# A recommendation tower on one core: turns, the last layer 2 and the first one-hot blocks change places

**Trace summary.** The page is one execution under the profiler, slowest core; times in us unless marked ns, Lnnn a source line. Parts: engine busy times, 40 slices in busy tenths (PEclk is TensorE's granted clock), DMA queues, the critical chain, the costliest instruction groups (busy, mean ns, idle before and its releaser), DMA issues.

```text
span 112.1 us, 2472 instructions
## 1 busy us (share of the span) xinstructions
PE 101.4 (90%) x995; PEld 70.3 (63%) x995; DVE 74.1 (66%) x193; ACT 42.2 (38%) x100; POOL 63.2 (56%) x72
## 2 busy tenths in 40 slices
PE   4979999999999999999979996993999679999791
PEld 4724455454545445455469676992899569996770
DVE  5499999999999999999200692089303953069401
ACT  4000859050506030406050990298106960195110
POOL 2487677767776777777777777777776000000000
PEclk9999999999999999999999999999999999999999
DMA  1999969573837399922112221222212000000000
GB/s 42 244 311 401 376 168 227 93 282 98 254 50 282 80 263 380 332 54 60 57 47 53 54 63 47 53 57 61 54 47 61 18 0 0 6 0 0 6 0 1
DMA packets 6796, 13.12 MB, mean 117 GB/s; under 512 B 1904, under 2 KB 4080, under 8 KB 6784
## 3 DMA queue, kind: packets, MB, share of 16 engines
q1 hardware_dynamic: 4560, 8.56, 23.4%
q0 software_dynamic: 2080, 4.26, 14.6%
q10 hardware_dynamic: 144, 0.13, 0.5%
HBM read 12.95 MB, written 0.00 MB: 116 GB/s over the span
## 4 chain that ended last, share of the span: by engine, by line
PE 68%; DVE 13%; ACT 12%; DMA 3%; issue 2%; DVEq 0%; ACTq 0%
PE pZ L263 14%; PE pZ L286 14%; PE pZ L268 14%; PE pZ L258 12%; ACT zT L455 8%; DVE zT L420 6%; PE pG L336 5%; PE pT L241 4%; DMA ids_all<-ids_small 3%; PE pT L315 3%; DVE hot L409 2%; ACT vec L455 2%; DVE zT L418 2%; DVE zT L423 2%; PE pH L305 2%
## 5 line engine op out<-in xcount | busy, mean ns | idle before, releaser
L227 POOL DMA_INDIRECT rows<-tbl,idx x65 | 62.4, 959 | 22.3 <-issue 19.5
L409 DVE TENSOR_SCALAR hot<-ids_all,row_s 128x512 bf16<-128x512 int16 x80 | 26.0, 394 | 1.7 <-DMA ids_all<-ids_small 1.7
L455 ACT ACTIVATE vec<-pZ 128x512 f32<-128x512 f32 (+1 forms) x9 | 11.5, 1278 | 37.6 <-PE pZ L268 37.6
L455 ACT ACTIVATE zT<-pZ 30x96 f32<-30x96 f32 x64 | 15.5, 242 | 21.4 <-PE pZ L286 20.5
L418 DVE COPY_PREDICATED zT<-take_s,pZ 32x96 f32<-32x96 int32 x16 | 4.2, 263 | 23.8 <-ACT zT L455 23.4
L263 PE MATMUL pZ<-hot,rest 128*128 128x512 bf16 x72 | 17.0, 379 | 0.7 <-DVE rest L398 0.7
L286 PE MATMUL pZ<-vec 128*64 128x54 f32 x512 | 15.8, 223 | 1.8 <-DVE zT L423 1.0
L258 PE MATMUL pZ<-hot,raw 128*128 128x512 bf16 x72 | 17.3, 379 | 0.0
L268 PE MATMUL pZ<-hot,low 128*128 128x512 bf16 x72 | 17.0, 379 | 0.0
L286 PEld LDWEIGHTS pZ<-vec 128*64 128x64 f32 x512 | 15.3, 138 | 2.4 <-ACT vec L455 1.2
L420 DVE COPY_PREDICATED zT<-take_s,pZ 30x96 f32<-30x96 int32 x48 | 12.5, 260 | 0.9
(11 more groups left out here) (37 smaller groups left out, 50.8 us busy)
## 6 DMA issues: line engine op xcount, KB each, us to landing
raw<-small SPq DMA_DIRECT2D x9, 512.0 KB, 4.1
ids_all<-ids_small SPq DMA_DIRECT2D x9, 128.0 KB, 4.9
rows<-tbl,idx POOLq DMA_INDIRECT x65, 2.7
w1z_s<-w1z SPq DMA_DIRECT2D x1, 768.0 KB, 5.4
w_s<-w SPq DMA_DIRECT2D x1, 512.0 KB, 6.3
raw<-small SPq DMA_DIRECT2D x1, 384.0 KB, 3.9
dnT<-dense SPq DMA_DIRECT2D x1, 256.0 KB, 6.1
w1d_s<-w1d SPq DMA_DIRECT2D x1, 256.0 KB, 4.7
```

What stands on the lines that cost most here:

```text
L227: pool.indirect_dma_start(rows[:, t, f, :], None, tables[f], bass.IndirectOffsetOnAxis(ap=idx[:, t, f:f + 1], axis=0)).then_inc(got[t][c], 16)
L409: dve.tensor_scalar(hot[:, n % RING, :], ids_all[:, o, :], row_s[:, k:k + 1], None, ALU.is_equal).then_inc(hot_done, 1)
L455: return act.activation(to, of, ACT.Copy)
```

**Old kernel.**

- time, median of 3: 113.94 us (113.76 to 114.66)
- the profiled execution: its own time: 113.86 us
- the profiled execution: its span in the trace: 112.1 us
- busy: PE / DVE / ACT / POOL: 101.4 / 74.1 / 42.2 / 63.2 us
- granted TensorE clock, all slices: 0.9 or more of full speed
- four transposes of a turn (the rise from one start to the next step's): 0.43 us
- layer 2 of a tile, eight matmuls, in the chain of waits: 1.73 us
- dense part of layer 1, eight matmuls, in the chain of waits: 0.89 us
- layer 1 of tile 0: start, and start of the turn behind it: 72.03, 74.82 us
- gathers: median from issue to landing, 60 to 89 us: 2.5 us
- last gather of tile 3 issued: 85.21 us

**Task.**

```python
e = jnp.stack([tbl_0[ids[:, 0]], ..., tbl_25[ids[:, 25]]], axis=1)     # 512 x 26 x 128
T = jnp.concatenate([r_dense[:, None, :], e], axis=1)
Z = jnp.einsum('bnd,bmd->bnm', T, T)
z = Z[:, iu0, iu1]                                                     # 351 pairs
h = jnp.concatenate([z, r_dense], axis=1)
h = jnp.maximum(h @ W_top1 + b_top1, 0.0)                              # 479 -> 512
h = jnp.maximum(h @ W_top2 + b_top2, 0.0)                              # 512 -> 256
y = h @ W_top3                                                         # 256 -> 1
```

**Modification.** In TensorE's list the turns of tiles 2 and 3 are spread out: two turns of tile 2 stand ahead of tile 1's products, and for tiles 1 and 2 one turn stands behind layer 1 and the rest ahead of the next products. ScalarE's list follows that order. Layer 2 of the last tile goes to the bank `pH` and its bias matmul is issued ahead of layer 1 of that tile. ScalarE makes the last two of the first table's eight one-hot blocks, each as Relu(1 - (row - id)^2) in two passes.

```diff
+OWN = 2
...
+        def sums2(t):
+            if t == NT - 1:
+                return pH[:, 0:N2 // P, :].rearrange("b s n -> b (s n)")
+            return pG[:, 0:N2]
...
-                    pe.wait_ge(hot_done, n + 1)
+                    if o == 0 and k >= HR - OWN:
+                        pe.wait_ge(own_done, k - (HR - OWN) + 1)
+                    else:
+                        pe.wait_ge(hot_done, n + 1 - (OWN if o else 0))
...
+            def layer2_bias():
+                pe.wait_ge(act1, NT - 1)
+                pe.matmul(sums2(NT - 1), ones[:, :], b2_s[0:1, :], start=True, stop=False)
...
-                last_tile = t == NT - 1
-                if last_tile:
-                    pe.matmul(pG[:, 0:N2], ones[:, :], b2_s[0:1, :], start=True, stop=False)
...
-            for t, c in filling(0):
-                turn(t, c)
+            turn(2, 0)
+            turn(2, 1)
             layer1_dense(0)
-            for t in range(1, NT):
-                dots(t)
-                layer1(t - 1)
-                if t < NT - 1:
-                    for u, c in filling(t):
-                        turn(u, c)
-                    layer2(t - 1)
-                    layer1_dense(t)
-            layer1_dense(NT - 1)
-            layer2(NT - 2)
-            layer1(NT - 1)
-            layer2(NT - 1)
+            turn(2, 2)
+            turn(2, 3)
+            dots(1)
+            layer1(0)
+            turn(3, 0)
+            layer2(0)
+            layer1_dense(1)
+            turn(3, 1)
+            dots(2)
+            layer1(1)
+            turn(3, 2)
+            layer2(1)
+            turn(3, 3)
+            turn(3, 4)
+            layer1_dense(2)
+            dots(3)
+            layer1(2)
+            layer1_dense(3)
+            layer2(2)
+            layer2_bias()
+            layer1(3)
+            layer2(3)
...
-                for k in range(HR):
+                for k in range(HR if o else HR - OWN):
                     one_hot(o, k)
...
+            act.wait_ge(ids_all_in[0], 16)
+            act.wait_ge(rows_done, 1)
+            for k in range(OWN):
+                row = row_s[:, HR - OWN + k:HR - OWN + k + 1]
+                act.activation(dist[:, k, :], ids_all[:, 0, :], ACT.Square, bias=row, scale=-1.0).then_inc(dist_done, 1)
+                act.wait_ge(dist_done, k + 1)
+                act.activation(hot[:, HR - OWN + k, :], dist[:, k, :], ACT.Relu, bias=1.0,
+                               scale=-1.0).then_inc(own_done, 1)
...
-            for t, c in filling(0):
-                keep(t, c)
-            for t in range(1, NT):
-                spread_even(t, range(Q - 1))
-                relu1(t - 1)
-                spread_even(t, range(Q - 1, Q))
-                if t < NT - 1:
-                    for u, c in filling(t):
-                        keep(u, c)
-            relu1(NT - 1)
+            for c in range(len(CHUNKS[2])):
+                keep(2, c)
+            spread_even(1, range(Q - 1))
+            relu1(0)
+            spread_even(1, range(Q - 1, Q))
+            keep(3, 0)
+            keep(3, 1)
+            spread_even(2, range(Q - 1))
+            relu1(1)
+            spread_even(2, range(Q - 1, Q))
+            for c in range(2, len(CHUNKS[3])):
+                keep(3, c)
+            spread_even(3, range(Q - 1))
+            relu1(2)
+            spread_even(3, range(Q - 1, Q))
+            relu1(3)
```

More of the change, by code:

```diff
@@ L99, in build @@
         hot = sb("hot", [P, RING, B], BF16)
+        dist = sb("dist", [P, OWN, B], BF16)
         vec = sb("vec", [P, NT, P, QP])
@@ L152, in build @@
         hot_done = sem("hot_done")
+        dist_done = sem("dist_done")
+        own_done = sem("own_done")
         picked = sem("picked")
@@ L182, in behind @@
             return first + [(1, c) for c in range(len(CHUNKS[1])) if min(NH - 4 + (c + 1) // 2, NH - 2) == o]
-        def filling(t):
-            return {0: [(2, 0), (2, 1)], 1: [(2, 2), (2, 3), (3, 0)], 2: [(3, c) for c in range(1, len(CHUNKS[3]))]}[t]
         block = ctx.enter_context(nc.Block())
@@ L324, in layer2 @@
                     pe.wait_ge(pick_kept, NH)
-                else:
+                elif t < NT - 1:
                     pe.wait_ge(shifted, t)
-                last_tile = t == NT - 1
-                if last_tile:
-                    pe.matmul(pG[:, 0:N2], ones[:, :], b2_s[0:1, :], start=True, stop=False)
                 pe.wait_ge(act1, t + 1)
                 for k in range(C1):
-                    if last_tile and k == C1 // 2:
+                    if t == NT - 1 and k == C1 // 2:
                         pe.wait_ge(act1, t + 2)
-                    last = pe.matmul(pG[:, 0:N2], h1[:, k, :], w2_s[:, k, :],
-                                     start=(k == 0 and not last_tile), stop=(k == C1 - 1))
+                    last = pe.matmul(sums2(t), h1[:, k, :], w2_s[:, k, :],
+                                     start=(k == 0 and t < NT - 1), stop=(k == C1 - 1))
                 last.then_inc(sum2, 1)
@@ L428, in layer3 @@
                 dve.wait_ge(sum2, t + 1)
-                of, to = pG[:, 0:N2], h2[:, 2, :]
+                of, to = sums2(t), h2[:, 2, :]
                 if t < NT - 1:
```

**Outcome.** New time over old: 0.9604, so faster.

The changed kernel takes 109.59 us, median of 4 runs (108.89 to 109.79), against 113.85 us for the kernel before (113.62 to 114.66): a ratio of 0.9604, 95% interval 0.9566 to 0.9641. The medians are 4.3 us apart; by the ratio it is 4.5 us (4.1 to 4.9).

A forecast was written before the change was run, and what follows sets the result against it. TensorE sets the pace in the last 45 us but idles at waits its own order makes; 2.0 + 2.0 us for two tiles and 0.6 for the bias product make 4.6, 113.94 to 109.3 us, range 108.5 to 110.5.

The forecast's parts named there:

- Two terms: Products of tiles 2 and 3, behind layer 1 of the tile before: each starts 2.0 us sooner through the new order.
- one too small: Final chain behind tile 3's products: moving the last tile's bias matmul out of it saves 0.6 us.
- The main cause: Tiles 1 and 2: TensorE's third turn waits 1.8 us each time for a bank ScalarE empties after all its copies.
- The size per tile: Tiles 1 and 2: 2.0 us each; tile 2's products start at about 78.9 instead of 80.93.
- The eight transposes moved ahead of tile 1's products: Two turns of tile 2 fall into TensorE's 1.02 us wait; tile 1's products start as before, at 68.16.
- The gather: Last one needed by tile 2's early turns: issued at 65.24, lands a median 2.5 us later, at about 67.7.
- ScalarE's one-hot gain: First table: two of eight blocks leave VectorE; the gain ends at the gather set by GpSimd's steady pace, none counted.
- The gain for TensorE at the start: First one-hots: about 0.6 us earlier for TensorE, if four ScalarE passes, estimated at 0.6 us each, keep up.
- The rival that the forecast named: Early turns hold TensorE: gathers some 3 us late, a table per new ScalarE function; near 113.5 us; chance of same 0.03.
- The bias product: Last tile, between last layer 1 and layer 2: its 0.62 us leaves the final chain.
- the masked copies: Behind tile 3's products: VectorE's masked copies set the end as before; no gain counted.

**Why the prediction held, and where its steps missed.**

**The time.** Forecast were 109.3 us (108.5 to 110.5) from 113.94; measured were 109.59, a ratio of 0.9604 (0.9566 to 0.9641). The forecast sum was 4.6 us, and 4.3 came by the medians. In the two traces the span is 4.4 us shorter: tile 2's products start 1.72 us earlier, tile 3's a further 1.84, and what follows them takes 0.8 us less. Two terms came out too large and one too small, which is part of why the total is so near.

**The main cause is the place of one turn in TensorE's list, and it was named rightly.** Before, three turns (four the second time, the last two of four transposes together) stood between layer 1 and layer 2, with two banks for them. The third had to wait until ScalarE, which was copying the tile's products, came to empty the first bank: 1.76 and 1.77 us of idle TensorE, once in each of two tiles. With one turn left there and the rest behind layer 2, TensorE waits only 0.5 us for the relu (ScalarE's step between the two layers). The starts of the products of tiles 1, 2 and 3 moved from 12.77 and 12.86 us apart to 11.02 and 11.02. With the order of the lists changed alone the kernel took 110.49 us against 113.83. With the old order put back into the changed kernel both waits, 1.75 us each, returned and it took 112.61 us. With nothing but the turns from the third on moved behind layer 2 in TensorE's list, the products stood 11.07 and 11.06 us apart.

**The size per tile was off by 0.2 to 0.3 us.** The forecast had 2.0 us for each of tiles 1 and 2; the traces show 1.72 and 1.84. The forecast took the relu's end, 75.81, as layer 2's start: in the trace the relu ends at 75.84 and layer 2 starts at 75.98. Layer 2 with the step into the dense part takes 1.81 us instead of 1.73, and the products start 0.53 us after the start of the turn ahead of them instead of 0.43.

**The eight transposes moved ahead of tile 1's products bring nothing measurable there.** The forecast kept the start of those products, 68.16, and it was 68.19. With the two turns put behind layer 1 again, but the third turn still behind layer 2, the kernel took 109.35 us, the same ratio of 0.9604, and the products stayed 11.1 us apart. A second turn there costs 0.1 us at most, as TensorE would wait for the relu anyway.

**The gather was the step with wrong parts and, by luck, a right end.** The forecast took GpSimd's pace as given: the last gather ahead of tile 1's products issued at 65.24, landing 2.5 us later at 67.7. In the trace it was issued at 64.50 and took 3.06 us, landing at 67.56: 0.74 us early and 0.56 late nearly cancel. The 0.74 us came with ScalarE's one-hot blocks: VectorE's first subtraction starts earlier, and GpSimd's third gather, beside it, took 1.02 us instead of 1.76. Why the landing took longer is open. The wait of 0.3 us for it puts GpSimd's list into the chain that ended last, with 42% of the span. The Trainium skill, Perfetto Trace Analysis, section "DMA Instruction — SWDGE (GPSIMD)", says that the profiled end of such an instruction is when its descriptors are written, not when the data has moved; the trace agrees, since GpSimd's record of this gather lasts 0.94 us and the rows land 3.06 us after the issue.

**That none of ScalarE's one-hot gain reaches the end is not borne out: its reason was wrong, and the size, 0.2 to 0.4 us, is not settled.** The forecast held that the gather, at GpSimd's fixed pace, swallows the gain. But the blocks move the gather too. Two traces whose first gathers start alike (4.26 and 4.29 us) differ ahead of tile 1's products only in these blocks: with the new order alone the products start at 68.37 us, in the changed kernel at 68.19, 0.2 us earlier. Without ScalarE's blocks the changed kernel took 110.02 us, 0.43 us more, with intervals of the two ratios (0.9628 to 0.9688 and 0.9566 to 0.9641) that just overlap, and GpSimd's whole list began 0.56 us later in its profiled execution.

The gain for TensorE at the start, forecast as 0.6 us if ScalarE keeps up, was 0.28 us: its second set of matmuls starts at 7.70 instead of 7.98. Its wait of 0.74 us for VectorE's first subtraction (which starts at 5.98 instead of 6.72) is gone, but its first set ends later, at 7.86 instead of 7.24. ScalarE did not keep up: its four passes took 0.63 to 0.72 us each, where 0.6 was estimated, and its last block was ready at 6.88 us, when VectorE's eighth had been ready at 6.80. The rival that the forecast named, a table for each of ScalarE's new functions and gathers some 3 us late, did not come: ScalarE has one table load of 1.28 us in both traces, which ends at 2.83 us in the changed kernel, ahead of the indices at 4.23, and the gather landed 0.56 us later than the median.

**The bias product was sized right.** From tile 3's products to the last layer 1 it is 10.53 us in both traces, as forecast: the masked copies set that stretch. From the start of the last layer 1 to the start of the last layer 2 it was 3.50 us and is 2.78: 0.72 us where 0.62 was forecast. Two pairs of kernels that differ in this product alone, each pair on one chip, are 0.47 us (110.49 and 110.02) and 0.86 us (111.0 and 110.14) apart.

**What to carry to other kernels.**

Before moving work into an idle gap, look at which instruction of an in-order list holds the rest up: here a turn that needed a late bank stood ahead of the eight matmuls of layer 2, which did not need it, and moving it behind them was worth 1.7 to 1.8 us a tile. Where two engines hand few banks back and forth, put the request for a bank after the work that the other engine will finish first (here the relu comes before the bank is emptied). When a wait disappears and the instruction behind it does not move, ask the chain of waits what took its place: here it was a gather, 0.3 us.

**What the runs showed of the hardware.**

A gather that GpSimd starts 0.26 to 1.01 us into VectorE's first subtraction of two operands in SBUF ends 0.81 to 0.83 us after that subtraction, in all seven traces (of eight) with such a start. Four of these gathers took 1.75 or 1.76 us (started 0.26 or 0.27 us into it), three 1.02 or 1.03 us (started 1.00 or 1.01 us into it), where most gathers take 0.94. In the kernel before:

```profile
6.72 1.21 DVE L398 TENSOR_TENSOR rest<-raw 128x1024 f32<-128x1024 f32 x1
...
6.98 1.76 POOL L227 DMA_INDIRECT rows<-tbl,idx  x1 [0.30 <-issue]
```

A gather started 0.01 us after the subtraction is not held: in the eighth trace it took its usual 0.94 us, and the subtraction 1.26 instead of 1.21. The same holds for all later tables in the changed kernel's trace: each such subtraction begins 0.01 or 0.02 us ahead of a gather and takes 1.27 us, and that gather 0.94 or 0.95. The Trainium skill, GPSIMD Engine Reference, section "8. Key points", says that GpSimd shares its SBUF interfaces with VectorE and contends with instructions of two SBUF inputs; the traces agree, as one of the two instructions is the longer for it, and why the order of the two starts decides which was not tried.

In the traces the first gather starts between 4.26 and 4.88 us, with the arrival of the indices. Where a gather is in the chain, this goes into the time.
